# A hybrid scan layer on eight cores: order of the pulled-in projections, and where the gate of the first block is computed

## The diff under test

In `ffn` the second PSUM bank is `ps_dt` instead of `ps_rbc`. In `heavy` the x projection of the second group of a pair is issued after the convolution of the first, no longer before it, and a pair has four steps instead of five. In `scan` the two single pulls of `heavy` become one double pull at the end of a state, after the first two exponentials of the next state. The gate products of block jb 0 are no longer computed ahead: they are issued after the block, through the two rotating banks.

```diff
--- before.py
+++ after.py
@@ -478,7 +478,7 @@
     def ffn(q):
         sxln, bxln = s_xln[q], b_xln[q]
         sx, bx = s_x[q], b_x[q]
-        banks2 = [(ps_xd, b_psxd), (ps_rbc, b_psrbc)]
+        banks2 = [(ps_xd, b_psxd), (ps_dt, b_psdt)]
         pend = []
         for j in range(NDM):
             w = j % 2
@@ -587,7 +587,7 @@
                     s_halo[:, 3 * j:3 * (j + 1)], xb[:, TC:TC + 3])))(),
                     reads=[b_xbs[j % 2]], writes=[b_halo[j]])
 
-            for j in pair:
+            def c_xz(j):
                 w = j % 2
                 dma(s_wfp[w][:, :].rearrange("p (k m) -> p k m", k=NDM),
                     d_wint[:, :, j, :].transpose([1, 0, 2]),
@@ -604,7 +604,6 @@
                 p.add("scalar", (lambda ps=ps, xb=xb: (lambda e: e.copy(
                     xb[:, 3:TC + 3], ps[:, 0:TC])))(),
                     reads=[bp], writes=[b_xbs[j % 2]])
-                yield
 
             def c_conv(j):
                 xb = s_xbs[j % 2]
@@ -635,7 +634,10 @@
                     ALU.add, ALU.mult)))(),
                     reads=[bca[0], bca[1]], writes=[b_xc[0][j]])
             j0, j1 = pair
+            c_xz(j0)
+            yield
             c_conv(j0)
+            c_xz(j1)
             yield
             c_xc(j0); c_hout(j0)
             c_conv(j1)
@@ -690,7 +692,6 @@
                     hp[0] += 1
 
         pending_v = []
-        zok = [False]
         zbanks = [(ps_m, b_psm), (ps_q, b_psq), (ps_rbc, b_psrbc),
                   (ps_mrbc, b_psmrbc)]
         for jb in range(NDI // JB):
@@ -813,14 +814,11 @@
                     pending_v.pop(0)()
                 em_z(2); em_car(2); em_y(1)
                 pull(1)
-                pull_h(1, 2 * jb)
                 em_z(3); em_car(3); em_y(2); em_y(3)
                 if n + 1 < NST:
                     em_dA(0, n + 1); em_dA(1, n + 1)
-                pull_h(1, 2 * jb)
-                if n == NST - 4:
-                    zok[0] = jb >= 1 or bg_done[0]
-                if zok[0] and n >= NST - 4:
+                pull_h(2, 2 * jb)
+                if jb >= 1 and n >= NST - 4:
                     zpre(n - (NST - 4))
             for jj, j in enumerate(js):
                 p.add("vector", (lambda j=j, jj=jj, sxc=sxc: (lambda e: e.scalar_tensor_tensor(
@@ -828,7 +826,7 @@
                     s_y[jj][:, :], ALU.mult, ALU.add)))(),
                     reads=[b_xc[0][j], b_Db, b_y[jj]], writes=[b_y[jj]])
             for jj, j in enumerate(js):
-                if zok[0]:
+                if jb >= 1:
                     ps, bp = zbanks[jj]
                 else:
                     w = j % 2
```

## The computation

```python
x = x + lti_scan(layernorm(x))          # 128 states, constant decay, plus x * D
x = x + ffn(layernorm(x))               # x @ ternary(W).T * scale
x = x + mamba(layernorm(x))
x = x + ffn(layernorm(x))

def mamba(x):
    x_branch, z_branch = split(x @ W_in)            # 2048 channels each
    x_conv = silu(causal_conv4(x_branch) + conv_b)
    dt_low, Bm, Cm = split(x_conv @ W_x)            # 64, 16, 16
    dt = sigmoid(dt_low @ W_dt + b_dt) * (DT_MAX - DT_MIN) + DT_MIN
    # for each channel and each of 16 states:
    #   h_t = exp(dt_t * A) * h_(t-1) + dt_t * x_t * B_t ;  y_t = sum over states of h_t * C_t
    y = (scan(dt, A, Bm, Cm, x_conv) + x_conv * D) * silu(z_branch)
    return y @ W_out
```

## The kernel as it stood

| | |
|---|---|
| time, median of 3 runs | 9215.4 us (9210.98 to 9216.2) |
| the profiled execution | 9214.47 us; span of the slowest core 9213.0 us |
| spans of the eight cores | 9189.2 to 9213.0 us |
| VectorE (DVE) busy | 7387.7 us, 80% |
| TensorE (PE) busy | 3703.6 us, 40%, mean granted clock 0.559 |
| ScalarE (ACT) busy | 2542.6 us, 28% |
| DMA | 510.27 MB, 55 GB/s |
| chain that ended last | DVE 46%, issue 26%, PE 17%, DMA 5%, ACT 4% |

### Its profile

The page is one execution under the profiler, slowest core; times in us unless marked ns, Lnnn a source line. Parts: engine busy times, 40 slices in busy tenths (PEclk is TensorE's granted clock), DMA queues, the critical chain, the costliest instruction groups (busy, mean ns, idle before and its releaser), DMA issues.

```text
span 9213.0 us, 57617 instructions; the slowest of 8 cores (9189.2 to 9213.0 us)
## 1 busy us (share of the span) xinstructions
PE 3703.6 (40%) x6786; PEld 761.9 (8%) x6786; DVE 7387.7 (80%) x10298; ACT 2542.6 (28%) x5369; POOL 0.2 (0%) x4
## 2 busy tenths in 40 slices
PE   1564334543355333553336433454334633351114
PEld 0110000100011000100001000010000100010000
DVE  2438996699956999489994899768996699959996
ACT  0122332233322333223332233223332233322221
POOL 0000000000000000000000000000000000000000
PEclk9565555555556555655556555555555555555555
DMA  4212221122221222212211122112221112211111
GB/s 171 88 43 51 58 57 42 52 54 55 56 41 49 55 56 58 55 37 57 60 50 48 48 57 58 46 46 57 56 55 42 53 53 55 57 50 48 50 50 44
DMA packets 727972, 510.27 MB, mean 55 GB/s; under 512 B 558963, under 2 KB 578676, under 8 KB 725492
## 3 DMA queue, kind: packets, MB, share of 16 engines
q1 hardware_dynamic: 727604, 506.60, 20.7%
HBM read 472.39 MB, written 34.08 MB: 55 GB/s over the span
## 4 chain that ended last, share of the span: by engine, by line
DVE 46%; issue 26%; PE 17%; DMA 5%; ACT 4%; DVEq 1%; SPq 0%; ACTq 0%
DVE s_h L775 17%; DVE s_zt L787 9%; DVE s_y L795 7%; DVE s_u L762 4%; PE ps_rbc L490 3%; PE ps_xd L490 2%; PE ps_m L433 2%; DVE s_h L770 2%; PE ps_q L437 2%; DVE s_x L870 1%; PE ps_a L598 1%; PE ps_b L598 1%; DMA s_tst<-x 1%; ACT s_dt L726 1%; DMA s_xc<-Win 1%
## 5 line engine op out<-in xcount | busy, mean ns | idle before, releaser
L775 DVE TENSOR_TENSOR_SCAN s_h<-s_da,s_Hcar,s_u 128x512 f32<-128x512 f32 x1792 | 2290.5, 1278 | 169.2 <-ACT s_Hcar L802 128.8
L756 ACT ACTIVATE s_da<-s_dt,s_Aneg 128x512 f32<-128x512 f32 x2048 | 1417.9, 716 | 2080.0 <-DVE s_h L775 1762.8
L762 DVE TENSOR_TENSOR s_u<-s_v,s_Bbc 128x512 f32<-128x512 f32 x2048 | 1363.4, 686 | 155.2 <-DMA s_Bbc<-bcr 100.5
L787 DVE TENSOR_TENSOR s_zt<-s_h,s_Cbc 128x512 f32<-128x512 f32 x1920 | 1295.5, 675 | 41.4 <-DVE s_y L795 2.3
L795 DVE TENSOR_TENSOR s_y<-s_y,s_zt 128x512 f32<-128x512 f32 x1920 | 1273.5, 684 | 0.0
L802 ACT COPY s_Hcar<-s_h 128x1 f32<-128x1 f32 x2048 | 388.9, 190 | 2478.3 <-DVE s_h L775 2235.5
L707 PE MATMUL ps_m<-s_xln,s_win 128*128 128x512 bf16 x256 | 149.5, 584 | 1849.6 <-DMA s_win<-wint 1755.1
L865 PE MATMUL ps_a<-s_yg,s_wo 128*128 128x512 bf16 x512 | 283.8, 554 | 378.2 <-DMA s_wo<-woutt 239.9
L865 PE MATMUL ps_b<-s_yg,s_wo 128*128 128x512 bf16 x512 | 282.5, 552 | 351.8 <-DMA s_wo<-woutt 268.8
L490 PE MATMUL ps_xd<-s_xln,s_wfp 128*128 128x512 bf16 x512 | 300.6, 587 | 226.6 <-DVE s_xln L471 121.3
L598 PE MATMUL ps_b<-s_xln,s_wfp 128*128 128x512 bf16 x536 | 287.6, 537 | 177.0 <-DVE s_x L870 46.9
(11 more groups left out here) (128 smaller groups left out, 3811.0 us busy)
## 6 DMA issues: line engine op xcount, KB each, us to landing
s_Bbc<-bcr SPq DMA_DIRECT2D x512, 256.0 KB, 3.2
s_Cbc<-bcr SPq DMA_DIRECT2D x512, 256.0 KB, 3.4
s_wfp<-wft SPq DMA_DIRECT2D x128, 256.0 KB, 3.1
s_wfp<-wint SPq DMA_DIRECT2D x128, 256.0 KB, 3.7
s_win<-wint SPq DMA_DIRECT2D x128, 256.0 KB, 3.9
s_wo<-woutt SPq DMA_DIRECT2D x256, 128.0 KB, 3.2
s_xc<-Win SPq DMA_DIRECT2D x8, 2048.0 KB, 10.2
s_tst<-x SPq DMA_DIRECT2D x32, 512.0 KB, 3.5
```

The lines of the kernel that those rows point to most:

```text
L756: p.add("scalar", (lambda jj=jj, idx=idx: (lambda e: e.activation(s_da[jj % 2][:, :], s_dt[jj][:, :], AF.Exp, scale=s_Aneg[:, idx:idx + 1] ...
L762: p.add("vector", (lambda jj=jj, np2=np2: (lambda e: e.tensor_mul(s_u[jj % 2][:, :], s_v[jj][:, :], s_Bbc[np2][:, :])))(), reads=[b_v[jj], ...
L775: p.add("vector", (lambda jj=jj, h2=h2, idx=idx: (lambda e: e.tensor_tensor_scan(s_h[h2][:, :], s_da[jj % 2][:, :], s_u[jj % 2][:, :], s_H ...
L787: p.add("vector", (lambda jj=jj, h2=h2, np2=np2: (lambda e: e.tensor_mul(s_zt[h2][:, :], s_h[h2][:, :], s_Cbc[np2][:, :])))(), reads=[b_h[ ...
```

## Timing with the edit

Slower: a run takes 4.3% more time than it did.

The changed kernel takes 9614.51 us (median of 8 runs, 9601.82 to 9622.35) against 9218.92 us for the kernel before in the same comparison: ratio 1.0429, 95% interval 1.0417 to 1.044. It is 396 us slower, about twice the 185 us that were forecast.

The account below looks back on a forecast made before the run. The prediction took VectorE as the limit, idle at seams where it waits for TensorE through ScalarE. Terms +88, +63, +18, +60, less 30, summed to +200 us, rounded down for overlapping waits: 9400 us, range 9280 to 9520.

Parts of the forecast that it names:

- Inside blocks 1 to 3: Scans wait as the second projection's copy precedes the third decay exponential: up to 3 us per 42 pairs, half taken, +60 us.
- The later pull: Work pulled after the next exponentials delays them less: 30 us given back of a 128.8 us wait.
- The late gate of block 0: Gate products rotating through two banks idle VectorE some 5 and 4 us, dt chain 2 more: 8 chunks, +88 us.
- The two pairs behind the last block and the first chunk's stage: Second projection leaves the scan's shadow, convolutions await copies: 9 us in 7 chunks, +63; 2.2 us for 8 pairs, +18.
- The other bank of the feed-forward: The feed-forward's bank change was claimed to cost about nothing.

## Review

### Why the prediction missed: the direction was right, one wait was priced too low and the merged step not at all

The change made the kernel 396 us slower, 9614.5 against 9218.9 us; the forecast was 9400 us, at most 9520. The main cause is the new stage of x projections and convolutions, its order and its merged step together: putting that stage back alone, with all else left as changed, brought the kernel to 9313.0 us, 301.5 us of the 396. The rest is the late gate of the first block, 78 us when the early gate was put back alone, and some 20 us of the double pull, which cost 19 us alone on the kernel before.

- *Inside blocks 1 to 3, a wait of up to 3 us for each of 42 pairs, half of it taken, +60 us.* This step failed, by its size. Here VectorE's wait before the scans grew by about 209 us: 42 waits of 4.8 to 5.7 us, 220 us together, where the kernel before had some 1.6 us in a chunk. The wait is the one named: ScalarE's copy of the second projection, which needs the first convolution and then its own projection, stands ahead of the third exponential. The price could have been added up from durations that were at hand: halo, copy 0.59 us, four convolution matmuls of about 0.73 us, a projection of 5.7 us, copy 0.59 us and exponential 0.72 us, with the handovers 11.4 us in the trace after (4380.36 to 4391.73), against 5.8 us that VectorE has left to do in the state (4380.36 to 4386.17). The difference is the 5.56 us that the trace shows. The forecast never added this chain up from the event that opens it, VectorE's halo copy at the state's end; its bound of 3 us was too low, and half of it was taken.
- *The merged step has no term in the forecast.* With the order alone put back (the second projection ahead of the first convolution again, still in one step) the kernel still took 9434.4 us, 121 us more than with the whole stage put back, where the four steps are five again. The copy of the second projection, the first convolution and its two activations then still stand ahead of the exponential in one state. Of the 210 us before the scans 85 us went with the order, and almost all that was left went with the fifth step. The changed order with five steps was not run, so what the order costs without the merged step is not shown.
- *The later pull gives 30 us back, out of a wait of 128.8 us.* The sign was wrong. The double pull alone, on the kernel before, cost 19 us (9237.3 against 9218.3) and left the wait before the scans as it was, 182 us against 181. That wait was not one to be had inside blocks 1 to 3: in one chunk of the kernel before, 18.9 us of it lie in the first 100 us of block 0 and 1.5 us in the 900 us after them. With the new stage the double pull costs more: that stage on the kernel before, with its single pulls, made it 240 us slower, not 301.5, and its six waits in a chunk were 23.4 us, not 32.2.
- *The late gate of block 0, 11 us in each chunk, +88 us.* Right. Putting the early gate back gave 78 us; VectorE waits 71 us before the gate's products, 8.9 us a chunk, where 9 us and 2 us more in the dt chain were forecast; that chain's wait grew by only 5 us (138.4 against 133.0).

The lines of one such end of block 0 in the changed kernel's timeline are these. The third product starts when VectorE has read its bank, and the two waits, 4.84 and 4.12 us, are the forecast 5 and 4 (the view names a matmul of the dt chain as what ended the second; the tanh that the product needs ended at 4362.75, 0.10 us ahead of it):

```profile
4350.57 0.58 PE L838 MATMUL ps_b<-s_xln,s_win 128*128 128x512 bf16 x1 [12.98 <-DVE s_da L846]
...
4357.25 0.69 DVE L846 SCALAR_TENSOR_TENSOR s_da<-s_zt,ps_b 128x512 f32<-128x512 f32 x1 [4.84 <-ACT s_zt L843]
...
4362.85 0.69 DVE L846 SCALAR_TENSOR_TENSOR s_da<-s_zt,ps_a 128x512 f32<-128x512 f32 x1 [4.12 <-PE ps_m L719]
```

- *The two pairs behind the last block and the first chunk's stage, where the second projection and each copy come out of the shadow of other work, +63 and +18 us.* Right: VectorE's wait before the end of a convolution grew by 92 us, 19 of it in the first chunk's stage (155.5 against 136.1 us) and about 10 us in each of the seven later chunks. In the timeline of one chunk's end after the change, the second projection (5048.28) follows the first convolution, and the second convolution waits 0.93 us for its own copy, as forecast:

```profile
5045.70 1.31 PE L614 MATMUL ps_a<-s_xbs,s_dg 128*128 128x512 bf16 x2 [18.62 <-ACT s_xbs L604]
...
5048.28 2.10 PE L598 MATMUL ps_b<-s_xln,s_wfp 128*128 128x512 bf16 x3
...
5054.97 2.78 PE L614 MATMUL ps_a<-s_xbs,s_dg 128*128 128x512 bf16 x4 [0.93 <-ACT s_xbs L604]
```

- *The other bank of the feed-forward costs nothing.* It was not run alone. Stage, late gate and double pull sum to 301.5 + 78 + 19 = 398 us of the measured 396, and VectorE's waits before the sums of the feed-forward are 258 us before (149.0 + 109.0) and 261 us after (133.1 + 127.6); neither leaves it a visible share. The forecast took some 15 us off its sum because waits overlap; here the parts add up without an overlap.

The Trainium skill, page "PSUM — Partial Sum Buffer", section "Engine vs sequencer instructions", says that the queues of ScalarE and VectorE are strictly first in, first out, and that matmuls start and complete in program order. The traces agree: with ScalarE's copy of the second projection moved one step later in its program, and TensorE's order kept, the wait before the scans fell from 390 to 204.5 us. That the time fell by 81 us only has the same reason on TensorE: the output products stand behind the second projection in its program, and VectorE's wait for them rose from 205 to 302 us.

### What to carry to other kernels

When background work is pulled into a loop, write down for each in-order engine what the pulled step puts ahead of the loop's next critical instruction, follow that chain through the other engines from the event that opens it, and subtract what the critical engine still has to do from that event on: the difference is paid at every pull. Do not round such a bound down by half; here it was 11.4 less 5.8 us, 42 times. And a chain that passes from one engine to another was better pulled in parts, in one state and the next: merging two of its steps cost 121 us here, with no instruction added. Where a wait is taken away at one engine, look at what it waits for next: here VectorE waited at the same pairs again, for TensorE.

### What was not expected of the hardware

Nothing in the units themselves: durations were as before (scans 1279 ns against 1278, the granted clock 0.559 in both). What was not expected is how a wait changes place: with the copy issued later, 186 us of wait before the scans went and 97 us came up before the output sums, where VectorE waits for TensorE instead of ScalarE.
